# A transformer block on one core: three PSUM banks for the routed rows, first head's projections at other blocks, rope sums in two blocks, and another order on ScalarE before the first Silu

## The chip, the cores and the metric

The kernel runs on one core of a Trainium2 chip. Its engines work side by side, each from its own queue in order: TensorE (PE; its weight loads are PEld), VectorE (DVE), ScalarE (ACT), GpSimd (POOL) and SyncE (SP), which here only issues DMAs. They wait for one another through semaphores. The metric is the device time of one execution in microseconds; the time of a kernel is the median of its runs.

## The reference

One layer over 2048 tokens of width 128: a layer norm, attention with 16 heads of 64 (rope and a Fourier term added to q and k), and a feed-forward part with 64 routed experts (top 8 of a softmax, hidden 32 each) and 2 shared ones (hidden 256 each). The Silu of the feed-forward result gates the attention result, which is added to x.

```python
xn = _layernorm(x)
# attention
q, k, v = split(xn @ w_qkv.T, 3)                      # 16 heads of 64
fenc = fourier @ w_fproj.T + b_fproj
q = q * cos + rotate_half(q) * sin + fenc
k = k * cos + rotate_half(k) * sin + fenc
s = softmax(q @ k.T * scale) @ v @ w_out.T + b_out
# feed-forward
probs = softmax(xn @ router_w + router_b)
tw, ti = top_k(probs, 8); tw = tw / sum(tw)
routed = sum_e cw_e * (silu(xn @ W1_e + B1_e) @ W2_e + B2_e)
shared = sum_i silu(xn @ SW1_i + SB1_i) @ SW2_i + SB2_i
out = x + s * silu(routed + shared)
```

## The kernel before

**Tiling.** All is kept transposed, 128 channels on the partitions and tokens in four chunks of 512. The experts' hidden units stand in one row of 2560: 16 blocks of 128 for the routed experts, then 4 for the shared. A float32 product is made of three matmuls over high and low parts (`mm3`, L450 to L454). So a hidden block of one chunk, called a **row** here and numbered n, goes: `up` on TensorE into a bank of `ps_h` (three matmuls); Silu on ScalarE; for a routed row Silu in place in the bank (`silu_routed`) and `weigh` on VectorE (L1067), which reads the bank, multiplies by the routing weights `cwx` and writes `hid`; a high part `hid_hi` on ScalarE (L836, `high_weighed`), queued behind the next row's Silu; a low part `hid_lo` on GpSimd (L1281, `low_hidden`); and `down` on TensorE into `ps_y`, four rows later in its queue (DOWN = 4). `hid` has four places.

**Order.** Rows 0 to 15 are the shared ones. Rows 16 to 31 are the routed rows of chunk 0 (the first sweep, `up(0, j, SHARED + j)`, row j = 0 to 15 of it). Then come 48 mixed blocks, B = 0 to 47, with row n = 32 + B. All engines walk the same tables: in block B TensorE does `up`, then the block's side item on a bank of its own, then `down` (and the turn of a chunk's gate at j = 6 of each 16, and the two bias matmuls, b2, at j = 4). Side items are the head 0 projections `("proj", c)` at PROJ_BLOCK, its values `("v", i)` at V_BLOCK, and from MAX_BLOCK on one `("max", ...)` tile per block, of which each needs rotated q and k in `qm1` and `km1`.

**The way of a projected chunk.** TensorE's `proj`; VectorE's two products by cos and sin (L1033, L1035) in block B; SyncE's four swap DMAs; VectorE's `rope_add` (L1057, L1059) in B + 4; ScalarE's `high_part` in B + 6; GpSimd's `low_part` (L1291) in B + 7; then SyncE moves keys and queries (`move_keys`, L371 and L374: part 0 needs chunks 0 and 1, part 1 chunk 2, part 2 chunk 3). The first max tile waits for part 0, the ninth for part 1, the thirteenth for part 2. VectorE's product of chunk c waits for `low_part` of chunk c - 2, whose buffer it takes.

**Banks.** `ps_h` is four banks: (0,0) and (1,0) take the rows in turn, by n % 2; (0,1) and (1,1) take the side items in turn up to item RING (block 41), the later ones go to `ps_a`. `ps_a`, three banks, lies over `ps_y`'s chunks 0 to 2 and is free as their gates are done. The wait in `up` for a routed row is that `weigh` of row n - 2 is done:

```python
            def up(tc, j, n):
                if n >= 2:
                    pe.wait_ge(sil_ready, min(n - 1, SHARED))
                if n >= SHARED + 2:
                    pe.wait_ge(hid_ready, n - SHARED - 1)
```

**VectorE's other work in the sweep.** Between the `weigh` of rows: the split of the routing weights (`split_cw`, L1002 and L1004), bounds for scaling (`bound_part`, `bound_diagonal`, `bound_first`, `bound_second`, `bound_third`), `split_weights` (L1009, L1011), and four `chunk_scale` (L1081) in B0 to B3.

**The start.** ScalarE takes the Sqrt for the norm (L745), four Fourier encodings (L749), high parts of the shared w1 and w2, then high and fp16 parts of x for four chunks (`x_half`, L760, `x_half16`, L766), the four router logits' copies (L776), the high part of the routed w1 (L779), the Exp and the first Silu (L798). GpSimd makes the high part of the routed w2 (L1274) and all low parts.

Attention follows, eight head pairs, bound by hand-written orders of the same kind.

## Time and profile before

| | us |
|---|---|
| median of 3 runs | 1362.08 |
| lowest, highest | 1359.82, 1362.47 |
| the profiled execution | 1361.55 |
| its span | 1359.8 |
| TensorE busy in the span | 1314.7 (97%) |
| VectorE, ScalarE, GpSimd busy | 1194.9, 1202.0, 1153.4 |
| mean granted clock of TensorE | 0.993 |

The span is the time between the first and last instruction that the profile shows; the execution's own time is 1.75 us more. Times of trace rows are counted from the span's start. The row's brackets name how long the engine stood idle before it and what ended that.

### The profile page before, as it was taken

To read this page: it belongs to the slowest core of one execution; us is meant where nothing else is said; L and a number is where in the kernel's file an instruction comes from. 1 tells how busy PE (TensorE), PEld (TensorE's weight loads), DVE (VectorE), ACT (ScalarE), POOL (GpSimd) and SP (SyncE) were. 2 spreads that over 40 slices of the span, in tenths; PEclk is the share of its full clock that TensorE was granted. 3 is DMA by queue.
4 is the path that set the end of the run, shared out by engine and by line. 5 is a ranking of instruction groups with operands and counts; after the bars stand their busy time and mean duration, and the time that the engine had idled before them with its cause. 6 is when DMAs were issued, how large, how long until landed. Compare 5 with 4: busy or idle time off the path is not lost.

```text
span 1359.8 us, 41844 instructions
## 1 busy us (share of the span) xinstructions
PE 1314.7 (97%) x17363; PEld 862.5 (63%) x17363; DVE 1194.9 (88%) x2143; ACT 1202.0 (88%) x1916; POOL 1153.4 (85%) x1190
## 2 busy tenths in 40 slices
PE   6988999999999999999999999999999999999997
PEld 3766656666666666666666666666656666666665
DVE  6687789998989898988999898989898999989885
ACT  5866689999999989989999999998999899989987
POOL 5866779897989889888989798988988898979867
PEclk9999999999999999999999999999999999999999
DMA  6001102020212112120202020212112020203101
GB/s 198 37 12 32 40 17 69 14 71 6 51 31 52 32 35 52 25 59 17 69 17 67 9 63 18 53 30 48 39 32 52 18 69 18 67 10 74 33 2 32
DMA packets 38876, 56.82 MB, mean 42 GB/s; under 512 B 9184, under 2 KB 20864, under 8 KB 38016
## 3 DMA queue, kind: packets, MB, share of 16 engines
q1 hardware_dynamic: 38688, 54.16, 15.9%
q8 instruction: 137, 2.24, 0.7%
q14 instruction: 51, 0.42, 0.1%
HBM read 11.01 MB, written 1.05 MB: 9 GB/s over the span
## 4 chain that ended last, share of the span: by engine, by line
PE 66%; ACT 12%; DVE 10%; POOL 6%; issue 5%; DMA 1%; SPq 0%; POOLq 0%; ACTq 0%; DVEq 0%
PE ps_s L660 12%; PE ps_s L661 12%; PE ps_a L475 11%; PE ps_o L688 6%; PE ps_o L687 6%; PE ps_o L685 6%; ACT ph L865 5%; POOL pl L1319 3%; DVE max_p L1022 3%; ACT ps_s L876 3%; ACT pf L873 2%; PE ps_a L498 2%; DVE pl L1161 1%; DVE turn L1033 1%; PE ps_h L452 1%
## 5 line engine op out<-in xcount | busy, mean ns | idle before, releaser
L1319 POOL TENSOR_TENSOR pl<-pf,ph 128x512 f16<-128x512 f32 x640 | 731.0, 1161 | 106.7 <-ACT pf L873 102.9
L1022 DVE TENSOR_REDUCE max_p<-ps_a 128x1 f32<-128x512 f32 x1007 | 677.4, 682 | 84.9 <-PE ps_a L475 72.0
L865 ACT ACTIVATE ph<-ps_s 128x1024 f16<-128x1024 f32 x512 | 529.8, 1035 | 74.6 <-PE ps_s L661 67.9
L685 PE MATMUL ps_o<-v,ph 128*128 128x65 f16 x4096 | 447.0, 192 | 3.1 <-POOL pl L1319 2.2
L687 PE MATMUL ps_o<-v,ph 128*128 128x64 f16 x4096 | 447.5, 193 | 0.0
L688 PE MATMUL ps_o<-v,pl 128*128 128x65 f16 x4096 | 446.1, 192 | 0.0
L685 PEld LDWEIGHTS ps_o<-v,ph 128*128 128x128 f16 x4096 | 380.6, 96 | 69.1 <-POOL pl L1319 3.1
L687 PEld LDWEIGHTS ps_o<-v,ph 128*128 128x128 f16 x4096 | 376.6, 96 | 69.0 <-issue 0.3
L660 PE MATMUL ps_s<-qm,km 128*128 128x512 f16 x1024 | 387.9, 379 | 10.8 <-DVE pl L1161 9.9
L661 PE MATMUL ps_s<-qm,km 66*128 66x512 f16 x1024 | 389.9, 381 | 0.0
L475 PE MATMUL ps_a<-km,qm 128*128 128x512 f16 x1007 | 382.1, 379 | 0.0
L688 PEld LDWEIGHTS ps_o<-v,pl 128*128 128x128 f16 x4096 | 377.8, 98 | 0.0
L873 ACT ACTIVATE pf<-ps_s 128x512 f32<-128x512 f32 x640 | 374.0, 610 | 0.0
L1161 DVE TENSOR_TENSOR pl<-ps_s,ph 128x512 f16<-128x512 f32 x384 | 261.6, 681 | 17.8 <-ACT ps_s L876 14.8
L876 ACT ACTIVATE ps_s<-ps_s 128x512 f32<-128x512 f32 x384 | 239.4, 623 | 0.0
L475 PEld LDWEIGHTS ps_a<-km,qm 128*128 128x128 f16 x1007 | 98.9, 98 | 132.1 <-DVE max_p L1022 17.1
L660 PEld LDWEIGHTS ps_s<-qm,km 128*128 128x128 f16 x1024 | 99.4, 97 | 89.0 <-DVE pl L1161 34.3
L1281 POOL TENSOR_TENSOR hid_lo<-hid,hid_hi 128x512 fp32r<-128x512 f32 x80 | 106.8, 1345 | 37.4 <-ACT hid_hi L836 35.4
L661 PEld LDWEIGHTS ps_s<-qm,km 66*128 66x128 f16 x1024 | 98.9, 97 | 54.1 <-issue 0.2
L1299 POOL TENSOR_TENSOR turn<-turn,swapped 128x512 f32<-128x512 f32 x60 | 76.1, 1268 | 4.7
L1297 POOL TENSOR_TENSOR swapped<-swapped,fenc 128x512 f32<-128x512 f32 x60 | 76.2, 1271 | 1.0 <-DMA swapped<-turn 0.9
L1291 POOL TENSOR_TENSOR qk_lo<-turn,qk_hi 128x512 f16<-128x512 f32 x64 | 74.0, 1157 | 1.8 <-ACT qk_hi L791 1.8
(197 smaller groups left out, 1407.5 us busy)
## 6 DMA issues: line engine op xcount, KB each, us to landing
swapped<-turn SPq DMA_DIRECT2D x256, 64.0 KB, 2.1
km<-qk_hi SPq DMA_DIRECT2D x32, 128.0 KB, 2.3
qm<-qk_hi SPq DMA_DIRECT2D x32, 128.0 KB, 2.4
qm<-qk_lo SPq DMA_DIRECT2D x32, 128.0 KB, 2.4
km<-qk_hi SPq DMA_DIRECT2D x64, 64.0 KB, 2.0
qm<-qk_hi SPq DMA_DIRECT2D x16, 256.0 KB, 3.5
km<-qk_lo SPq DMA_DIRECT2D x16, 256.0 KB, 4.1
w_sb<-w SPq DMA_DIRECT2D x2, 1024.0 KB, 6.8
```

What stands on the lines that cost most here:

```text
L475: last = mm(dst, qm1[a][:, q0:q0 + P], km1[a][:, kc * 512:(kc + 1) * 512], start=True, stop=True)
L660: mm(dst, km1[a][:, kt], qm1[a][:, q], start=True, stop=False)
L661: last = mm(dst, km2[a][0:DH + 2, kt], qm2[a][0:DH + 2, q], start=False, stop=True)
L685: mm(dst[:, 0:OW], ph[:, L % 4, c], v_sb[a][:, kt, 0:OW], start=(kt == 0 and qt == 0), stop=False, skip_group_check=True)
L687: mm(dst[:, 0:DH], ph[:, L % 4, c], v_sb[a][:, kt, VW - DH:VW], start=False, stop=False, skip_group_check=True)
L688: last = mm(dst[:, 0:OW], pl[:, L % 4, c], v_sb[a][:, kt, 0:OW], start=False, stop=(kt == NT - 1), skip_group_check=True)
L865: nc.scalar.activation(ph[:, L % 4, :].rearrange("p (i q) -> p i q", i=2), ps_s[:, L % 2, :, :], ACT.Exp, scale=SCALE)\
L873: nc.scalar.activation(pf[:, n % PF, :], ps_s[:, L % 2, i, :], ACT.Exp, scale=SCALE).then_inc(exp_pool, 1)
L876: nc.scalar.activation(ps_s[:, L % 2, 0, :], ps_s[:, L % 2, 0, :], ACT.Exp, scale=SCALE).then_inc(exp_dve, 1)
L1022: V.tensor_reduce(max_p[:, U % 2, qt, kc:kc + 1], src, AX.X, ALU.max).then_inc(aux_free, 1)
L1161: V.tensor_tensor(pl[:, L % 4, 0:QC], ps_s[:, L % 2, 0, :], ph[:, L % 4, 0:QC], ALU.subtract).then_inc(pl_dve, 1)
L1319: G.tensor_tensor(pl[:, L % 4, c], pf[:, n % PF, :], ph[:, L % 4, c], ALU.subtract).then_inc(pl_pool, 1)
```

## The change

- **Banks.** Routed rows go through three banks, (1,0), (0,0), (0,1), and `up` waits for `weigh` of row n - 3. Side items have (1,1) alone up to the first max tile (item TWO), then `ps_a`'s first bank and (1,1) in turn up to RING. A table, BEFORE, holds which item had the bank last. The bound's transposed tile lies in (1,1) now.
- **Blocks.** Projections at 4, 9, 15, 21 instead of 4, 11, 18, 25; values at 6, 11, 17, 26 instead of 7, 14, 21, 28; max tiles from 23 instead of 22; the last split of routing weights at 12 instead of 9.
- **Rope.** The two sums of `rope_add` stand in B + 4 and B + 5; `high_part` is in B + 7, `low_part` in B + 8.
- **ScalarE's start.** Two encodings and the copy of w1s ahead of the Sqrt, two behind it; the high part of the routed w2 comes from GpSimd to ScalarE, ahead of `x_hi`; the fp16 parts of x are interleaved with the logits' copies.

The diff, cut to its core:

```diff
-PROJ_BLOCK = (4, 11, 18, 25)
-V_BLOCK = (7, 14, 21, 28)
-MAX_BLOCK = 22
+PROJ_BLOCK = (4, 9, 15, 21)
+V_BLOCK = (6, 11, 17, 26)
+MAX_BLOCK = 23
...
+TWO = len([it for work in AT_BLOCK[:MAX_BLOCK] for it in work])
...
+def item_bank(k):
+
+    if k < TWO:
+        return 3
+    return (0, 3)[(k - TWO) % 2] if k < RING else k % 3
+
+
+LAST_OF = [0, 0, 0, 0]
+BEFORE = []
+for _k in range(len(ORDER)):
+    BEFORE.append(LAST_OF[item_bank(_k)])
+    LAST_OF[item_bank(_k)] = _k + 1
...
         def aux_bank(k):
-
-            return ps_h[:, k % 2, 1, :] if k < RING else ps_a[:, k % 3, :]
-
-        def aux_before(k):
-
-            if k < RING:
-                return max(k - 1, 0)
-            return k - 2 if k >= RING + 3 else 0
+            return ps_h[:, 1, 1, :] if item_bank(k) == 3 else ps_a[:, item_bank(k), :]
+
+        def routed_bank(m):
+
+            return (ps_h[:, 1, 0, :], ps_h[:, 0, 0, :], ps_h[:, 0, 1, :])[m % 3]
...
+                if k == TWO:
+                    pe.wait_ge(gate_done, 1)
                 if k == RING:
                     pe.wait_ge(gate_done, 3)
-                if aux_before(k) > 0:
-                    pe.wait_ge(aux_free, on_dve(aux_before(k)))
+                if BEFORE[k] > 0:
+                    pe.wait_ge(aux_free, on_dve(BEFORE[k]))
...
             def up(tc, j, n):
 
-                if n >= 2:
-                    pe.wait_ge(sil_ready, min(n - 1, SHARED))
-                if n >= SHARED + 2:
-                    pe.wait_ge(hid_ready, n - SHARED - 1)
+                if n == SHARED:
+                    pe.wait_ge(sil_ready, SHARED)
+                elif 2 <= n < SHARED:
+                    pe.wait_ge(sil_ready, n - 1)
+                if n >= SHARED + 3:
+                    pe.wait_ge(hid_ready, n - SHARED - 2)
...
+                bank = routed_bank(n - SHARED) if n >= SHARED else ps_h[:, n % 2, 0, :]
...
         @block.scalar
         def _(act):
-            act.wait_ge(var_ready, 1)
-            nc.scalar.activation(rs[:, 1, :], rs[:, 0, :], ACT.Sqrt).then_inc(std_ready, 1)
             act.wait_ge(ld_four, 3 * DMA)
...
+            take_encoding(0)
+            take_encoding(1)
             act.wait_ge(ld_w1s, DMA)
             nc.scalar.activation(w1_hi[:, SH:], w1s_sb[:], ACT.Copy).then_inc(w1_high, 1)
+            act.wait_ge(var_ready, 1)
+            nc.scalar.activation(rs[:, 1, :], rs[:, 0, :], ACT.Sqrt).then_inc(std_ready, 1)
+            take_encoding(2)
+            take_encoding(3)
             act.wait_ge(ld_w2s, DMA)
             nc.scalar.activation(w2_hi[:, SH:], w2s_sb[:], ACT.Copy).then_inc(w2_high, 1)
...
+            act.wait_ge(ld_w2, DMA)
+            nc.scalar.activation(w2_hi[:, 0:SH], w2_sb[:], ACT.Copy).then_inc(w2_high, 1)
...
-                    if B - 6 in PROJ_BLOCK:
-                        high_part(PROJ_BLOCK.index(B - 6), 0, True)
+                    if B - 7 in PROJ_BLOCK:
+                        high_part(PROJ_BLOCK.index(B - 7), 0, True)
...
-                if B in (5, 9):
-                    split_cw(2 + B // 9)
+                if B in (5, 12):
+                    split_cw(2 + B // 12)
...
                 if B - 4 in PROJ_BLOCK:
-                    rope_add(PROJ_BLOCK.index(B - 4))
+                    rope_first(PROJ_BLOCK.index(B - 4))
+                if B - 5 in PROJ_BLOCK:
+                    rope_second(PROJ_BLOCK.index(B - 5))
...
-            pool.wait_ge(ld_w2, DMA)
-            G.tensor_copy(w2_hi[:, 0:SH], w2_sb[:]).then_inc(w2_high, 1)
...
-                if B - 7 in PROJ_BLOCK:
-                    low_part(PROJ_BLOCK.index(B - 7), 0)
+                if B - 8 in PROJ_BLOCK:
+                    low_part(PROJ_BLOCK.index(B - 8), 0)
```

VectorE's queue from B5's split of routing weights on, before (`hid` is `weigh`, `cw` the split, `v_0` the values' split, `swapped` and the second `turn1` the rope sums):

```order
L1002 CAST cw<-cwx 128x512
L1004 TENSOR_TENSOR cw<-cwx,cw 64x512
L1067 TENSOR_TENSOR hid<-ps_h,cwx 128x512 x2
L1072 COPY gate<-ps_y 128x512
L1040 CAST v_0<-ps_h 128x4x64
L1042 TENSOR_TENSOR v_0<-ps_h,v_0 128x4x64
L1067 TENSOR_TENSOR hid<-ps_h,cwx 128x512
L1057 TENSOR_TENSOR swapped<-swapped,fenc 128x512
L1059 TENSOR_TENSOR turn1<-turn1,swapped 128x512
L1067 TENSOR_TENSOR hid<-ps_h,cwx 128x512
L1002 CAST cw<-cwx 128x512
L1004 TENSOR_TENSOR cw<-cwx,cw 64x512
```

Both rope sums stand together, between two `weigh`, and a split of routing weights follows one `weigh` later. The same place in the change, from the values' split of B6 on:

```order
L1053 CAST v_0<-ps_h 128x4x64
L1055 TENSOR_TENSOR v_0<-ps_h,v_0 128x4x64
L1083 TENSOR_TENSOR hid<-ps_h,cwx 128x512
L1088 COPY gate<-ps_y 128x512
L1083 TENSOR_TENSOR hid<-ps_h,cwx 128x512
L1070 TENSOR_TENSOR swapped<-swapped,fenc 128x512
L1083 TENSOR_TENSOR hid<-ps_h,cwx 128x512
L1046 SCALAR_TENSOR_TENSOR turn1<-ps_h,rope_scale,cos_sb 128x512
L1048 SCALAR_TENSOR_TENSOR turn2<-ps_h,rope_scale,sin_sb 128x512
L1075 TENSOR_TENSOR turn1<-turn1,swapped 128x512
L1083 TENSOR_TENSOR hid<-ps_h,cwx 128x512 x2
```

The two rope sums no longer stand next to each other: a `weigh` is between them, and projection 1's products come ahead of the second; the second split of routing weights has left this stretch.

TensorE's queue around the first max tile, before, from the last matmul of B21's values (`w_lo,xh16`) through B21's `down` (`ps_y`) and B22's `up` (`ps_h<-x`) to the first tile (`km1_0,qm1_0`):

```order
L454 MATMUL ps_h<-w_lo,xh16 128x64
L452 MATMUL ps_y<-hid_hi,w2_hi 128x512
L453 MATMUL ps_y<-hid_hi,w2_lo 128x512
L454 MATMUL ps_y<-hid_lo,w2_hi 128x512
L452 MATMUL ps_h<-x_hi,w1_hi 128x512
L453 MATMUL ps_h<-x_hi,w1_lo 128x512
L454 MATMUL ps_h<-x_lo,w1_hi 128x512
L475 MATMUL ps_h<-km1_0,qm1_0 128x512
```

Values stand in the block before the tile. In the change, from the end of B22's `down` on:

```order
L583 MATMUL ps_y<-eye_sb,gate_t 128x128 x4
L464 MATMUL ps_h<-x_hi,w1_hi 128x512
L465 MATMUL ps_h<-x_hi,w1_lo 128x512
L466 MATMUL ps_h<-x_lo,w1_hi 128x512
L489 MATMUL ps_a<-km1_0,qm1_0 128x512
```

The first tile stands one block later, behind the gate's turn, and in `ps_a` instead of `ps_h`.

ScalarE's queue at the start, before:

```order
L745 ACT_TABLE_LOAD
L745 ACTIVATE rs<-rs 128x16
L749 ACTIVATE fenc<-ps_h,bf_sb 128x512 x4
L753 ACTIVATE w_hi<-w1s_sb 128x512
L755 ACTIVATE w_hi<-w2s_sb 128x512
L760 ACTIVATE x_hi<-ps_y 128x512 x2
L766 ACTIVATE xh<-ps_y 128x512
```

The Sqrt (`rs`) is first. In the change:

```order
L765 ACT_TABLE_LOAD
L765 ACTIVATE fenc<-ps_h,bf_sb 128x512 x2
L771 ACTIVATE w_hi<-w1s_sb 128x512
L773 ACT_TABLE_LOAD
L773 ACTIVATE rs<-rs 128x16
L765 ACTIVATE fenc<-ps_h,bf_sb 128x512 x2
L777 ACTIVATE w_hi<-w2s_sb 128x512
L779 ACTIVATE w_hi<-w_sb 128x2048
L783 ACTIVATE x_hi<-ps_y 128x512 x4
```

One table load more, the Sqrt's, stands in the queue, and the copy of the routed w2 ahead of `x_hi`.

## Rows read from the trace of the kernel before

**Rows 1.** Windows: stretch, length, busy us of each engine, clock, DMA share.

```profile
54.00:180.00 126.00, 112.45 (x514) 81.37 (x513) 101.64 (x157) 83.36 (x140) 89.58 (x73) 0.97 0.09 22
200.00:1340.00 1140.00, 1130.13 (x16320) 734.07 (x16317) 1030.13 (x1818) 1053.44 (x1682) 1001.90 (x1068) 1.00 0.16 40
```

**Rows 2.** Waits from 54 to 180 us: in total, times, longest.

```profile
PE ps_h L452 <- DVE hid L1067: 9.0, 7, 2.1
```

**Rows 3.** Timeline, TensorE: two `up` in a row; start, length.

```profile
78.99 0.39 PE L452 MATMUL ps_h<-x_hi,w_hi 128*128 128x512 f32 x1
...
80.38 0.39 PE L452 MATMUL ps_h<-x_hi,w_hi 128*128 128x512 f32 x1
```

**Rows 4.** Timeline, VectorE and TensorE, first sweep to block B4.

```profile
68.48 1.56 DVE L1002 CAST cw<-cwx 128x512 fp32r<-128x512 f32 x1
...
70.08 1.79 DVE L1004 TENSOR_TENSOR cw<-cwx,cw 64x512 fp32r<-64x512 f32 x1
...
72.73 0.47 PE L452 MATMUL ps_h<-x_hi,w_hi 128*128 128x512 f32 x1 [1.93 <-DVE hid L1067]
...
77.39 0.69 DVE L1067 TENSOR_TENSOR hid<-ps_h,cwx 128x512 f32<-128x512 f32 x1 [2.30 <-ACT ps_h L805]
...
89.79 0.47 PE L452 MATMUL ps_h<-x_hi,w_hi 128*128 128x512 f32 x1
...
92.06 0.68 DVE L1067 TENSOR_TENSOR hid<-ps_h,cwx 128x512 f32<-128x512 f32 x1
```

**Rows 5.** Timeline, blocks B4 to B18.

```profile
92.66 0.73 DVE L1033 SCALAR_TENSOR_TENSOR turn<-ps_h,rope_scale,cos_sb 128x512 f32<-128x512 f32 x1
...
100.10 0.43 DVE L1042 TENSOR_TENSOR v<-ps_h,v 128x256 f16<-128x256 f32 x1
...
101.04 1.74 DVE L1057 TENSOR_TENSOR swapped<-swapped,fenc 128x512 f32<-128x512 f32 x1
...
105.20 0.47 PE L452 MATMUL ps_h<-x_hi,w_hi 128*128 128x512 f32 x1 [2.09 <-DVE hid L1067]
...
117.44 0.47 PE L452 MATMUL ps_h<-x_hi,w_hi 128*128 128x512 f32 x1 [1.13 <-DVE hid L1067]
```

**Rows 6.** Line L1059, the second rope sum: shortest, median, longest in ns.

```profile
L1059 DVE TENSOR_TENSOR turn<-turn,swapped x4: 691/1648/1672, 102.8 to 146.3; 128x512 f32<-128x512 f32 x4
```

**Rows 7.** Timeline: moved keys, the first max tile, B24.

```profile
124.19 1.13 SPq L371 DMA_DIRECT2D km<-qk_hi  x2
...
128.46 0.46 PE L475 MATMUL ps_h<-km,qm 128*128 128x512 f16 x1 [2.94 <-DMA qm<-qk_lo]
...
133.49 0.39 PE L452 MATMUL ps_h<-x_hi,w_hi 128*128 128x512 f32 x1
```

**Rows 8.** Timeline, TensorE: B32, the thirteenth max tile, B47.

```profile
148.72 0.47 PE L452 MATMUL ps_h<-x_hi,w_hi 128*128 128x512 f32 x1 [1.43 <-DVE hid L1067]
...
157.70 0.38 PE L475 MATMUL ps_h<-km,qm 128*128 128x512 f16 x1 [1.54 <-DMA km<-qk_hi]
...
176.63 0.58 PE L452 MATMUL ps_h<-x_hi,w_hi 128*128 128x512 f32 x1
```

**Rows 9.** The chain that ended last: the gate's turn in B38.

```profile
162.48 0.89 PE ps_y L566 x8
```

**Rows 10.** Timeline of the start.

```profile
5.45 7.19 PE L504 MATMUL ps_h<-four_sb,wf_sb 32*128 32x512 f32 x8 [5.45 <-DMA four_sb<-four]
...
11.06 0.21 ACT L745 ACTIVATE rs<-rs 128x16 f32<-128x16 f32 x1 [9.06 <-DVE rs L944]
...
16.90 1.28 DVE L963 TENSOR_TENSOR x_lo<-ps_y,x_hi 128x512 fp32r<-128x512 f32 x2
...
25.28 1.90 ACT L779 ACTIVATE w_hi<-w_sb 128x2048 fp32r<-128x2048 f32 x1
...
29.57 1.28 ACT L798 ACT_TABLE_LOAD   x1
```

**Rows 11.** DMA issues: KB each, us from issue to landing (the routed w2).

```profile
w_sb<-w SPq DMA_DIRECT2D x1, 1024.0 KB, 5.8
```

More of the change, by code:

```diff
@@ L541, in up @@
             def up(tc, j, n):
-                if n >= 2:
-                    pe.wait_ge(sil_ready, min(n - 1, SHARED))
-                if n >= SHARED + 2:
-                    pe.wait_ge(hid_ready, n - SHARED - 1)
+                if n == SHARED:
[4 more added lines that the diff above has]
+                    pe.wait_ge(hid_ready, n - SHARED - 2)
                 c = slice(j * P, (j + 1) * P)
                 tok = bass.ts(tc, 512)
-                mm3(ps_h[:, n % 2, 0, :], w1_hi[:, c], w1_lo[:, c], x_hi[:, tok], x_lo[:, tok]).then_inc(h_ready, 1)
+                bank = routed_bank(n - SHARED) if n >= SHARED else ps_h[:, n % 2, 0, :]
+                mm3(bank, w1_hi[:, c], w1_lo[:, c], x_hi[:, tok], x_lo[:, tok]).then_inc(h_ready, 1)
             def down(tc, j, n):
@@ L612, in _ @@
                     pe.wait_ge(bound_ready, 1)
-                    nc.tensor.transpose(ps_h[0:5, 0, 1, 0:P], bound[:, 0:5], eye_sb[:]).then_inc(bound_turned, 1)
+                    nc.tensor.transpose(ps_h[0:5, 1, 1, 0:P], bound[:, 0:5], eye_sb[:]).then_inc(bound_turned, 1)
                 if j == 11:
@@ L743, in _, with take_encoding @@
         def _(act):
-            act.wait_ge(var_ready, 1)
-            nc.scalar.activation(rs[:, 1, :], rs[:, 0, :], ACT.Sqrt).then_inc(std_ready, 1)
             act.wait_ge(ld_four, 3 * DMA)
-            for c in range(4):
+            def take_encoding(c):
                 act.wait_ge(fenc_ready, c + 1)
@@ L750, in _ @@
                                      bias=bf_sb[:, 0:1]).then_inc(fenc_done, 1)
+            take_encoding(0)
+            take_encoding(1)
             act.wait_ge(ld_w1s, DMA)
             nc.scalar.activation(w1_hi[:, SH:], w1s_sb[:], ACT.Copy).then_inc(w1_high, 1)
+            act.wait_ge(var_ready, 1)
+            nc.scalar.activation(rs[:, 1, :], rs[:, 0, :], ACT.Sqrt).then_inc(std_ready, 1)
+            take_encoding(2)
+            take_encoding(3)
             act.wait_ge(ld_w2s, DMA)
             nc.scalar.activation(w2_hi[:, SH:], w2s_sb[:], ACT.Copy).then_inc(w2_high, 1)
-            def x_half(c):
+            act.wait_ge(ld_w2, DMA)
+            nc.scalar.activation(w2_hi[:, 0:SH], w2_sb[:], ACT.Copy).then_inc(w2_high, 1)
+            for c in range(4):
                 act.wait_ge(xt_ready, c + 1)
@@ L760, in x_half @@
                 nc.scalar.activation(x_hi[:, t], ps_y[:, t], ACT.Copy).then_inc(x_high, 1)
-            def x_half16(c):
-                act.wait_ge(x_split, c + 1)
-                t = slice(c * 512, (c + 1) * 512)
-                nc.scalar.activation(xh16[:, t], ps_y[:, t], ACT.Copy).then_inc(x16_high, 1)
-            x_half(0)
-            for c in range(1, 4):
-                x_half(c)
-                x_half16(c - 1)
-            x_half16(3)
             act.wait_ge(ld_rw, 2 * DMA)
@@ L803, in silu_routed @@
                 act.wait_ge(h_ready, n + 1)
-                bank = ps_h[:, n % 2, 0, :]
+                bank = routed_bank(n - SHARED)
                 nc.scalar.activation(bank, bank, ACT.Silu, bias=b1_sb[:, j:j + 1]).then_inc(sil_ready, 1)
@@ L1057, in rope_add, with rope_second @@
                 V.tensor_tensor(swapped[:, c % 2, :], swapped[:, c % 2, :], fenc[:, c * 512:(c + 1) * 512], ALU.add).then_inc(rope_a, 1)
+            def rope_second(c):
                 dve.wait_ge(rope_a, c + 1)
@@ L1066, in weigh @@
                 dve.wait_ge(low_ready, n - 3)
-                V.tensor_tensor(hid[:, j % 4, :], ps_h[:, n % 2, 0, :], cwx[:, t], ALU.mult).then_inc(hid_ready, 1)
+                V.tensor_tensor(hid[:, j % 4, :], routed_bank(n - SHARED), cwx[:, t], ALU.mult).then_inc(hid_ready, 1)
             def keep_gate(tc):
@@ L1096, in bound_diagonal @@
                 dve.wait_ge(bound_turned, 1)
-                link(V.tensor_reduce(bound[0:5, 5:6], ps_h[0:5, 0, 1, 0:P], AX.X, ALU.max))
+                link(V.tensor_reduce(bound[0:5, 5:6], ps_h[0:5, 1, 1, 0:P], AX.X, ALU.max))
                 V.tensor_scalar(diag[0:5, 0:5], eye_sb[0:5, 0:5], bound[0:5, 5:6], None, ALU.mult).then_inc(bound_diag, 1)
```

12 lines of the change are left out of this document (7 added, 5 removed).

## The prediction

> **What bounds the kernel now.** I read the table of windows first. Between 200 and 1340 us TensorE is busy 1130.1 of 1140 us; the order of work there, once the first two head pairs are fed, is the same in both programs. From 54 to 180 us, where the routed rows are computed and all moved instructions lie, it is busy 112.5 of 126 us and no other engine is full: VectorE 101.6, GpSimd 89.6, ScalarE 83.4 [rows 1]. That stretch, and the start ahead of it, are where a gain can come from, and since the attention that follows is bound by TensorE throughout, whatever is gained there should arrive at the end.
>
> Then the waits of that stretch: TensorE waits 9.0 us in seven places for `weigh` (the `hid` product on VectorE), since a routed row may overwrite its bank only when `weigh` has read it [rows 2]. An undisturbed block takes 80.38 - 78.99 = 1.39 us [rows 3], six matmuls at 0.23. In such a block Silu ends about 1.4 us after the block's start and `weigh` at 2.1. With two banks the bank is wanted at 2.8: slack 0.7 us. VectorE loses more than that wherever side work is queued: the split of the routing weights (1.56 and 1.79), so that TensorE stands still 1.93 us before 72.73 [rows 4]; the two rope operations of a chunk (1.74 for the first, 1.65 the median of the second), 2.09 us before 105.20 [rows 5, 6]. Two more stops of TensorE are for transfers: 2.94 us for `qm` at 128.46 [rows 7] and 1.54 us for `km` at 157.70 [rows 8].
>
> **Three banks, first sweep and blocks 0 to 3.** Block B4 starts at 89.79 now [rows 4]; I look for its new start. With three banks the bank is wanted 1.39 us later: slack 2.1. But a second path closes before: product, `hid_hi` copy (queued behind the next Silu), GpSimd 1.3, then `down` four blocks on; its slack is some 1.9 us, so the third bank buys 1.2 to 1.4 us of slack per disturbance, once, since ScalarE and GpSimd with 1.3 us of work for each 1.39 hardly catch up. Up to the split at 68.48 VectorE was the busy one and starts it at the same time; the bank of row 9 is free no sooner than 72.6 [rows 4]. TensorE, though, has done row 11's `up` by then, waits only about 1 us for the diagonal that VectorE makes next, and row 12 starts near 73.3. Its `weigh` comes near 75.1 where it came at 77.39: 2.3 us earlier. From there to `weigh` of B4 (92.06, ending 92.7) VectorE's queue is nearly unbroken: bound_second, bound_third, split_weights, four chunk scales. The whole chain moves forward by 2.1 to 2.3, to an end at 90.6. TensorE may now run three rows ahead of it instead of two, which is worth another 1.4: B4 starts near 86.3. **Term 1: -3.5 us** (bounds: -1.5 if the path over GpSimd holds it back everywhere, -4.5 if nothing but VectorE does). The first routed row must now wait for the Silu of the row just before it, since bank (1,0) is that row's: 0.2 us, taken into the term.
>
> **Blocks 4 to 23.** VectorE's queue from the end of `weigh` of B4 (90.6) to the end of projection 2's two products in B15: eleven `weigh` at 0.67, 7.4; three projections' pairs (B4, B9, B15; 0.73 each, overlapped, 1.33 a pair [rows 5]), 4.0; two V splits at 0.75 (two operations of 0.43, overlapped [rows 5]), 1.5; a gate copy 0.6; two splits of routing weights, which took 3.35 at 68.48 [rows 4] and would take 1.1 with nothing in the way: I take 5.3 for both; four rope operations, 1.74 and 1.65 where they met GpSimd's work, 0.69 where not [rows 6]: 6.3; 0.4 for one wait on ScalarE. Sum 25.5, so 116.1. TensorE's own work to there is shorter, and the banks let it run only three rows ahead.
> Here the change also **adds a wait**. Up to B23 everything for the first head goes through one bank, (1,1), where two alternated. So V of B6, B11 and B17 waits for the projection's products two blocks before (B4, B9, B15), which had a bank of their own. Behind that wait stand the block's `down` and the next `up`. In undisturbed blocks it has 0.7 us to spare. At B6 I find 1.0 and at B11 1.5 us of waiting, both of which TensorE would have spent waiting for `weigh` soon after; at B17 it reaches V at 113.2 and waits until 116.1, and this one is paid. Then V (0.45, an estimate from 768 columns at 0.23 per 512) and `down` 0.7: B18 starts at 117.2, against 117.44 in the trace [rows 5]; all of term 1 is gone again at that point, but projection 2 is already done, and the split of routing weights is three blocks later than before.
> From B18 TensorE sets the pace: B18 to B23 are 6 x 1.39, plus b2 0.47, projection 3 0.7, the gate turn 0.89 [rows 9], one max tile 0.23, 10.6 in all: B24 starts at 128.0 where it started at 133.49 [rows 7]. In between lies the largest single thing, **the moved keys**: now the four transfers of keys start at 124.19, as soon as chunk 1's low_part is done, and the first max tile, called four blocks after low_part's block, goes at 128.46, 4.3 us later [rows 7]. In the change the distance is six blocks (B17 to B23). By my times low_part ends near 121.7, keys land near 126.0, and TensorE reaches the tile at 126.9: no wait, 0.9 to spare. **Terms 1 and 2 together -5.5 us, so term 2 is -2.0** (bounds: +2.0 if every VectorE operation of this kind is stretched to 1.74 or more; -5.0 if none is, when TensorE's own work from B4, 20 x 1.39 and 6.9 of side work, 34.7 us, becomes the bound).
>
> **Blocks 24 to 46.** From 133.49 to the start of B47 at 176.63 are 43.1 us [rows 7, 8]. Gone: 1.6 at B32 (idle 1.43 and a slow restart) and the 1.54 for `km` at B36 [rows 8], since chunk 3 has its low_part at B29, seven blocks ahead, instead of B32; projection 3 less a max tile, 0.45. Added: chunk 3's sums lie in B25 and B26 beside a max tile and V. VectorE then has 2.6 and 3.1 us for blocks of 1.62 and falls 2.4 behind; a max tile's bank is wanted after two blocks, which gives 1.2 to 1.6: 1.0 us lost near B29. **Term 3: -2.8** (bounds -1.8 and -3.8).
>
> **The start.** The Sqrt moves behind two encodings and the copy of w1s, so a table load of 1.28 stands before it [rows 10]. Encoding 1 is ready at about 9.1 (the fourth of eight passes between 5.4 and 11.6), copy and load end near 11.7, against 11.06 for the Sqrt now: +0.7 on the way to `xn`. The copy of w2 (1.90, as for w1) comes to ScalarE ahead of `x_hi`. Its load lands 5.8 us after its issue [rows 11], which begins at 8.7, at 14.5, so the copy ends at 16.4. In the trace VectorE takes the first `x_lo` at 16.90 [rows 10], after `xn`; in the change it would be 17.7; `x_hi` at 16.5 to 17.1 is in time. Against these 0.8 us: the first logits' copy no longer queues behind the last two fp16 copies, and the logits go through TensorE and ScalarE interleaved. I bring the w1 copy to 24.9, now 25.28, and the first Silu to 30.5, now 30.85 [rows 10]. GpSimd loses a copy of 1.9 but then waits for w1 all the same. **Term 0: -0.2** (bounds -0.8 and +1.5, the latter if w2 lands two us later).
> The row shows a table load as 1.28 us and the next Silu right behind it [rows 10]. The Trainium skill, "ScalarE: Activation LUTs", What ACT_TABLE_LOAD costs, adds a drain of about 1.38 us to each switch; by that the Sqrt would be 1.4 us later still and the forecast some 1.4 us higher. No row here shows such a drain.
> The rope sums in two blocks cost the same VectorE time; only their place differs, and the two halves never leave VectorE more than 1.7 us behind at once. The same addition on the same shape takes 0.69 at best and 1.65 in the median [rows 6]. The Trainium skill, "SBUF — State Buffer", Who interferes with whom, says that a VectorE operation with two SBUF inputs, or in a two-port mode, and a GpSimd operation exclude each other for the whole instruction; the trace agrees so far as both lengths occur, 0.69 and 1.65. By that rule a denser stream on GpSimd makes more of them long.
>
> **Sum:** -0.2 - 3.5 - 2.0 - 2.8 = -8.5 us. The profiled execution took 1361.55 (span 1359.8), the median is 1362.08, so 1353.0 to 1353.6; I say 1353.5.
>
> **Rivals.**
> Less gain: the third bank only hands TensorE's wait from `weigh` to `down`, which waits for GpSimd. For it: GpSimd's 1.3 per 1.39 and its idle behind ScalarE. Against it: its slack of 1.9 exceeds the waits seen but one. Term 1 shrinks to -1.5 and the one-bank waits cost 1 more: 1356.5. Chance 0.17.
> More gain: VectorE's SBUF operations fall into GpSimd's pauses. Term 2 becomes -5.0 and term 3 -3.8: 1349.5. For it: where GpSimd pauses, such an operation takes its 0.69 [rows 6]. Against it: with fewer stops GpSimd pauses less. Chance 0.13.
> No change, the sweep's gain eaten at V2: the time stays within 2.7 us of now if VectorE lags at B17 about 6 us more than I find. Chance 0.05.
> Slower: the one bank itself. Each of V0, V1, V2 waits for VectorE's lag less 0.7 us, with `down` and `up` behind it. I pay 2.9 us for one place. To be slower by 2.7 us the three places together must cost 11.2 more, 3.7 each, so a lag of over 5 us at each of them; the longest lag in the trace is about 3.3 us (behind the split of routing weights). Chance 0.03. That the change does not do what it says I leave out: the order of the instructions shows it.
>
> **Numbers.** The forecast (gain 6 to 11 us) has 0.62. The range 1350.0 to 1358.0 holds it, most of the first rival and a part of the second. A measurement tells 0.2%, 2.7 us, from no change: faster 0.92, same 0.05, slower 0.03.
>
> **What would show it.** In the profile after: the first Silu near 30.7; TensorE's waits for `weigh` in the first sweep gone but for one at the diagonal; B4 near 86.3; V2's first matmul waiting 2 to 4 us for VectorE's projection product near 116; no wait for `qm` at the first max tile nor for `km` at the thirteenth; B24 near 128, B47 near 168; and the attention 8.5 us earlier and equally long. Wrong would be a wait on the keys that remains, `down` waiting on `hid_lo` where `up` waited on `weigh`, or ScalarE idle at 14 to 18 us for longer than 1 us in its wait for w2.

## The result, and the profile after

| | before | after |
|---|---|---|
| median, us | 1361.57 (4 runs) | 1348.82 (4 runs) |
| lowest, highest | 1359.82, 1362.47 | 1348.50, 1349.51 |
| the profiled execution | 1361.55 | 1348.50 |
| its span | 1359.8 | 1346.7 |
| mean granted clock | 0.993 | 0.996 |

The ratio is 0.9908, 95% interval 0.9896 to 0.9921: 12.5 us less (12.8 by the medians), where 8.5 were forecast and 1350.0 was the lower end of the range. Less time was right; the size was not. The kernel before has one run more here than ahead of the prediction, so its median differs. A profile shows one execution of a kernel, and a median all of them; for the changed kernel the profiled one is the shortest of the four.

Windows of the changed kernel, in the columns of [rows 1]:

```profile
56.00:165.00 109.00, 106.42 (x509) 78.83 (x509) 95.48 (x155) 81.68 (x138) 92.06 (x72) 1.00 0.11 26
187.00:1327.00 1140.00, 1129.75 (x16299) 733.61 (x16298) 1029.60 (x1817) 1053.25 (x1681) 1002.27 (x1067) 1.00 0.17 39
```

The windows are set by hand, so their lengths are no measurement; their idle time is: TensorE idles 2.6 us in this stretch, where it idled 13.5 in [rows 1], with nearly the same number of matmuls. The attention is as it was (1129.8 busy of 1140).

TensorE's waits in the changed kernel from 56 to 170 us (in total, times, longest):

```profile
PE ps_h L464 <- DVE turn L1048: 2.0, 2, 1.1
PE ps_h L464 <- ACT hid L811: 0.2, 1, 0.2
PE ps_h L464 <- DVE hid L1083: 0.2, 1, 0.2
PE ps_a L489 <- DVE max_p L1035: 0.2, 1, 0.2
```

The 9.0 us of [rows 2] behind `weigh` are 0.2. There is no wait for `qm` or `km`, and none for GpSimd. The new entry, 2.0 us behind VectorE's projection product, is the one-bank wait that the change adds. A fourth entry, 0.2 us behind `max_p`, is a max tile's bank at B29.

I split both profiled executions at the starts of the first `up` of the sweep (row 16), of B4, B24 and B47:

| stretch | before | after | difference | forecast |
|---|---|---|---|---|
| to row 16 | 53.98 | 56.18 | +2.2 | -0.2 (the start) |
| row 16 to B4 | 35.81 | 29.98 | -5.8 | -3.5 |
| B4 to B24 | 43.70 | 37.11 | -6.6 | -2.0 |
| B24 to B47 | 43.14 | 39.64 | -3.5 | -2.8 |
| B47 to the end | 1183.2 | 1183.8 | +0.6 | 0 |

The timeline of the changed kernel at these and other places that answer to [rows 4, 5, 7, 8]:

```profile
70.12 0.42 DVE L1015 CAST cw<-cwx 128x512 fp32r<-128x512 f32 x1
70.57 1.67 DVE L1017 TENSOR_TENSOR cw<-cwx,cw 64x512 fp32r<-64x512 f32 x1
...
86.16 0.39 PE L464 MATMUL ps_h<-x_hi,w_hi 128*128 128x512 f32 x1
...
89.78 0.68 DVE L1083 TENSOR_TENSOR hid<-ps_h,cwx 128x512 f32<-128x512 f32 x1
...
91.83 0.20 PE L464 MATMUL ps_h<-w_hi,xh 128*128 128x64 f16 x1 [0.90 <-DVE turn L1048]
...
110.72 0.74 DVE L1048 SCALAR_TENSOR_TENSOR turn<-ps_h,rope_scale,sin_sb 128x512 f32<-128x512 f32 x1
...
111.51 0.20 PE L464 MATMUL ps_h<-w_hi,xh 128*128 128x64 f16 x1 [1.07 <-DVE turn L1048]
...
112.66 0.39 PE L464 MATMUL ps_h<-x_hi,w_hi 128*128 128x512 f32 x1
...
117.29 1.13 SPq L383 DMA_DIRECT2D km<-qk_hi  x2
...
122.35 0.39 PE L489 MATMUL ps_a<-km,qm 128*128 128x512 f16 x1
...
123.27 0.39 PE L464 MATMUL ps_h<-x_hi,w_hi 128*128 128x512 f32 x1
...
162.91 0.58 PE L464 MATMUL ps_h<-x_hi,w_hi 128*128 128x512 f32 x1
```

B4 starts at 86.16, where 86.3 was forecast, although the start is two microseconds late. VectorE reaches the end of projection 2's products at 111.46, where 116.1 was forecast. The values of B6 and B17 wait 0.90 and 1.07 us for the projection's products. Keys leave at 117.29 and the first max tile is taken 5.1 us later without a wait.

The start of the changed kernel, ScalarE (compare [rows 10]):

```profile
10.77 1.28 ACT L773 ACT_TABLE_LOAD   x1
12.07 0.21 ACT L773 ACTIVATE rs<-rs 128x16 f32<-128x16 f32 x1
...
16.21 1.91 ACT L779 ACTIVATE w_hi<-w_sb 128x2048 fp32r<-128x2048 f32 x1 [2.26 <-DMA w_sb<-w]
...
32.74 0.69 ACT L811 ACTIVATE hid<-ps_h,b_sb 128x512 f32<-128x512 f32 x1
```

and its load of the routed w2, in the columns of [rows 11]:

```profile
w_sb<-w SPq DMA_DIRECT2D x1, 1024.0 KB, 7.5
```

The Sqrt starts 1.0 us later than before, right behind its table load. ScalarE then idles 2.26 us for w2, which took 7.5 us to land instead of 5.8, and the first Silu is at 32.74 instead of 30.85. An idle time of over 1 us at this place was one of the prediction's signs of being wrong.

### The profile page after: what moved, and what is told of

It reads as the page before. It is cut to its first block, busy times and chain, and to the rows that moved or that the text cites. A ratio compares the mean times of both kernels' runs of the same rounds, so it can differ in the third digit from the quotient of the medians.

```text
span 1346.7 us, 41783 instructions
## 1 busy us (share of the span) xinstructions
PE 1310.6 (97%) x17363; PEld 860.3 (64%) x17363; DVE 1190.6 (88%) x2143; ACT 1204.7 (89%) x1918; POOL 1156.1 (86%) x1189
## 3 DMA queue, kind: packets, MB, share of 16 engines
HBM read 11.01 MB, written 1.05 MB: 9 GB/s over the span
## 4 chain that ended last, share of the span: by engine, by line
PE 66%; ACT 12%; DVE 9%; POOL 6%; issue 4%; DMA 1%; SPq 1%; POOLq 0%; ACTq 0%; DVEq 0%
PE ps_s L677 12%; PE ps_s L678 12%; PE ps_a L489 11%; PE ps_o L705 6%; PE ps_o L704 6%; PE ps_o L702 6%; ACT ph L878 5%; DVE max_p L1035 3%; POOL pl L1335 3%; ACT ps_s L889 3%; ACT pf L886 2%; PE ps_a L512 2%; DVE pl L1179 2%; DVE turn L1046 2%; PE ps_h L464 1%
## 5 line engine op out<-in xcount | busy, mean ns | idle before, releaser
L1297 POOL TENSOR_TENSOR hid_lo<-hid,hid_hi 128x512 fp32r<-128x512 f32 x80 | 110.0, 1390 | 18.2 <-ACT hid_hi L849 16.2
## 6 DMA issues: line engine op xcount, KB each, us to landing
km<-qk_hi SPq DMA_DIRECT2D x32, 128.0 KB, 2.3
qm<-qk_hi SPq DMA_DIRECT2D x32, 128.0 KB, 2.4
qm<-qk_lo SPq DMA_DIRECT2D x32, 128.0 KB, 2.4
```

## The experiments

Two questions were open. Which part carries the 12.5 us? And why was VectorE 4.5 us quicker through B4 to B15 than summed? All ratios are to the kernel before. Every difference inside a kernel is read from its one profiled execution.

**Three banks alone.** The changed kernel with the old blocks, the old rope sums and the old start:

```diff
-PROJ_BLOCK = (4, 9, 15, 21)
-V_BLOCK = (6, 11, 17, 26)
-MAX_BLOCK = 23
+PROJ_BLOCK = (4, 11, 18, 25)
+V_BLOCK = (7, 14, 21, 28)
+MAX_BLOCK = 22
...
-                if B in (5, 12):
+                if B in (5, 9):
...
-                if B - 5 in PROJ_BLOCK:
-                    rope_second(PROJ_BLOCK.index(B - 5))
+                    rope_second(PROJ_BLOCK.index(B - 4))
```

> The kernel before with one part of the change: three banks for the routed rows, one bank for the side items up to the first max tile. Blocks of projections and values, rope sums together, and the start are as before. Theory A (the third bank carries most of the gain, since it lets TensorE pass VectorE's pile-ups, and the moved keys give the rest): the start of B4 moves from 89.8 to about 84 (the changed kernel gained 5.8 us between row 16 and B4, and this one does not lose 1.9 at the start); the wait for the keys at B22 (2.9 us) stays or grows, because TensorE arrives earlier but so do the keys; total 5 to 8 us less than before. Rival R (the third bank only hands the wait on, the block table is what counts): B4 at 88 or later, total within 2 us of before.

Measured: 1355.40, ratio 0.9960 (0.9945 to 0.9975), 5.4 us less. Row 16 at 54.48, B4 at 84.46. The first max tile of this kernel:

```profile
121.02 0.57 PE L489 MATMUL ps_a<-km,qm 128*128 128x512 f16 x1 [4.43 <-DMA qm<-qk_lo]
```

Theory A holds, though the interval (3.4 to 7.5 us less) goes beyond its 5 to 8. The sweep is 5.8 us shorter, and of it 1.5 us are given back at the tile: its wait has grown from 2.94 [rows 7] to 4.43.

**The block table alone.** The kernel before with the new blocks (two banks each, rope sums together, old start).

```diff
-PROJ_BLOCK = (4, 11, 18, 25)
-V_BLOCK = (7, 14, 21, 28)
-MAX_BLOCK = 22
+PROJ_BLOCK = (4, 9, 15, 21)
+V_BLOCK = (6, 11, 17, 26)
+MAX_BLOCK = 23
...
-                if B in (5, 9):
-                    split_cw(2 + B // 9)
+                if B in (5, 12):
+                    split_cw(2 + B // 12)
```

> The kernel before with one part of the change: projections at blocks 4, 9, 15, 21, values at 6, 11, 17, 26, max tiles from 23, the last split of routing weights at 12. Two banks for the rows and two for the side items, rope sums together, the start as before. Theory A: B4 stays at 89.8; no wait for the keys at the first max tile (2.9 us now) nor at the thirteenth (1.5); the stops of TensorE behind the rope sums stay; total 3 to 6 us less than before. Rival R: 7 us or more less.

Measured: 1354.30, ratio 0.9952 (0.9934 to 0.9971), 6.5 us less, half a microsecond past the end of what Theory A allowed and as much short of Rival R's 7; the interval, 3.9 to 9.0 us, holds both. The key waits are gone, and TensorE still stops for `weigh` five times between B8 and B28. B4 at 88.93.

**Two banks in the changed kernel.** Only the banks undone.

```diff
-            return (ps_h[:, 1, 0, :], ps_h[:, 0, 0, :], ps_h[:, 0, 1, :])[m % 3]
+            return (ps_h[:, 0, 0, :], ps_h[:, 1, 0, :])[m % 2]
...
-    if k < TWO:
-        return 3
-    return (0, 3)[(k - TWO) % 2] if k < RING else k % 3
+    if k < RING:
+        return 3 + k % 2
+    return k % 3
...
-                if n >= SHARED + 3:
-                    pe.wait_ge(hid_ready, n - SHARED - 2)
+                if n >= SHARED + 2:
+                    pe.wait_ge(hid_ready, n - SHARED - 1)
```

> The changed kernel with banks as before: two for the routed rows, two in turn for the side items; blocks, rope sums in two blocks and the start as changed. Theory A: the stops of TensorE for weigh come back in the first sweep, B4 near 91.5 instead of 86.2; total 5 to 8 us more than the changed kernel. Rival R (the block table and the split of the rope sums carry the gain): less than 3 us more.

Measured: 1351.07, ratio 0.9938 (0.9914 to 0.9961), that is 4.1 us more than the changed kernel by the ratios, with intervals that overlap, and 2.3 by the medians. By the ratios that lies between both expectations, by the medians in Rival R's; its four runs spread from 1348.80 to 1354.01, and the profile is of the shortest. In it, row 16 to B4 takes 34.31 us against 29.98, 4.3 more. Not all of this is the bank: the split of routing weights in the sweep took 3.32 us here and 2.09 in the changed kernel. The kernel with the new start alone, below, has two banks and a split of 2.09 like the changed kernel's, and takes 33.07. So at equal splits the third bank is worth 3.1 us, and the longer split 1.2. B4 to B24 takes 36.2 against 37.1: where side items have two banks of their own, the waits at B6 and B17 do not exist. The third bank takes from one place and gives at another.

**The new start alone.**

```diff
-            act.wait_ge(var_ready, 1)
-            nc.scalar.activation(rs[:, 1, :], rs[:, 0, :], ACT.Sqrt).then_inc(std_ready, 1)
...
+            take_encoding(0)
+            take_encoding(1)
...
+            act.wait_ge(ld_w2, DMA)
+            nc.scalar.activation(w2_hi[:, 0:SH], w2_sb[:], ACT.Copy).then_inc(w2_high, 1)
```

> The kernel before with one part of the change: ScalarE's new order at the start, with the high part of the routed w2 on ScalarE ahead of x_hi. Theory: the first Silu comes 1.5 to 2.2 us later (ScalarE stands idle for the w2 load until about 16.2 us, and Sqrt is 1 us later behind its table load), and the time is 1 to 2 us longer than before. Rival, the forecast's own term: first Silu 0.2 us earlier, time the same within 0.5 us.

Measured: 1360.15 (10 runs), ratio 0.9988 (0.9979 to 0.9998), so 0.8 us less by the medians and 0.3 to 2.9 by the interval; the first Silu at 30.23, 0.6 us earlier than before, in the profile of the shortest of the ten. My theory after the result fell; the sign of the forecast's term stands, and its size of -0.2 is if anything too small. In this run the load took 5.2 us to land; in the other eleven experiments it took 4.9 to 5.9, and 5.8 in the kernel before. The 7.5 us of the changed kernel's profile stands alone among fourteen profiled executions. Whether its other three executions, which took up to 1.0 us longer, had it too is not known.

**The old start in the changed kernel; w2's copy on GpSimd; w2's copy behind `x_hi`.** Three ways to take the risk of that load away.

```diff
+            act.wait_ge(var_ready, 1)
+            nc.scalar.activation(rs[:, 1, :], rs[:, 0, :], ACT.Sqrt).then_inc(std_ready, 1)
+            act.wait_ge(ld_four, 3 * DMA)
+            for c in range(4):
...
+            pool.wait_ge(ld_w2, DMA)
+            G.tensor_copy(w2_hi[:, 0:SH], w2_sb[:]).then_inc(w2_high, 1)
```

> The changed kernel with ScalarE's and GpSimd's start as before (Sqrt first, w2's high part on GpSimd). Theory: first Silu near 30.9 instead of 32.7, everything after it 1.9 us earlier, time 1.5 to 2 us less than the changed kernel. Rival: the two microseconds come back in the shared rows, where TensorE waits for other things; time the same within 0.5 us.

> The changed kernel with the high part of the routed w2 back on GpSimd; ScalarE's order otherwise as changed. Theory (of the 1.9 us lost, the larger part is ScalarE's idle time for the w2 load and the 1.9 us copy ahead of x_hi, about 1 us is the Sqrt): first Silu about 31.3 to 32.0, time about 1 us less than the changed kernel. Rival (it is the Sqrt alone): first Silu within 0.3 of 32.7.

> The changed kernel with ScalarE's copy of the routed w2 behind the four x_hi copies instead of ahead of them. Theory: x_hi starts as soon as its transposes are there, the copy fills ScalarE's pause of 1.4 us before the first logits, and the first Silu comes 0.5 to 1.5 us earlier than 32.7. Rival: the 1.9 us copy now delays the first logits' copy by as much as it delayed x_hi, first Silu within 0.3 of 32.7.

The second has only the last two lines; the third moves the two ScalarE lines behind the loop over `x_hi`. Measured: 1347.52, 1348.27 and 1347.92, ratios 0.9906, 0.9907 and 0.9906, each with an interval of about 0.0018 to both sides. First Silu at 30.84, 30.82 and 31.42. The first Silu came as expected in the first (near 30.9) and the third (31.2 to 32.2), and earlier than the 31.3 to 32.0 of the second. But it is compared with one late load, and with an ordinary load the new start alone gave 30.23. The gains by the medians, 1.3, 0.6 and 0.9 us, are within the intervals; the whole time neither shows nor refutes the 1.5 to 2 and the 1 us expected of the first two.

**The rope sums together.** The changed kernel, both sums in B + 4.

```diff
-                if B - 5 in PROJ_BLOCK:
-                    rope_second(PROJ_BLOCK.index(B - 5))
+                    rope_second(PROJ_BLOCK.index(B - 4))
```

> The changed kernel with the two rope sums of a chunk back in one block, B + 4 (the rest as changed). Theory P (two operations with SBUF operands back to back each wait for one of GpSimd's, whose next operation gets in between them, while a weigh between them leaves GpSimd room): the second sum takes 1.6 us in the median instead of 1.1, the pair 3.0 to 3.4 us of VectorE instead of 2.0 to 2.2, and the time is 1 to 3 us longer than the changed kernel. Rival Q (splitting only spreads the same VectorE time): median of the second sum unchanged within 0.2, and less than 0.7 us longer, since three banks hide it.

Measured: 1349.88, ratio 0.9918 (0.9903 to 0.9933), 1.1 us over the changed kernel by the medians and within the intervals. But the durations are clear. The second sum (shortest, median, longest in ns), first together, then as changed:

```profile
L1075 DVE TENSOR_TENSOR turn<-turn,swapped x4: 1540/1654/1666, 96.3 to 128.2; 128x512 f32<-128x512 f32 x4
```

```profile
L1075 DVE TENSOR_TENSOR turn<-turn,swapped x4: 930/1110/1647, 100.2 to 129.7; 128x512 f32<-128x512 f32 x4
```

The first sums are alike in both (median 0.89 and 0.88). So the median second sum directly behind the first costs 1.65, as in [rows 6], and 1.1 with a `weigh` between them. It is a shift in odds and no rule: the fourth second sum takes 1.65 in the changed kernel too, `weigh` or not. Over all profiles but that of the next experiment, of 20 second sums right behind the first 17 took 1.54 us or more and three 0.69; of 32 apart from it eight did, the fourth in each kernel, and the others took 0.68 to 1.20. From the end of B4's `weigh` to projection 2's products VectorE needs 22.6 us here and 21.0 in the changed kernel, and B4 to B24 takes 38.7 instead of 37.1. The pairs together were 2.4 to 3.2, shorter than I had expected. Rival Q's unchanged median is refuted, and Theory P's lengths are borne out in the main; what it is worth in whole time is about 1 us and not resolved.

**GpSimd's operation half as long.** The low part of the routed rows for 256 of 512 columns; the rest of it is left out.

```diff
-                G.tensor_tensor(hid_lo[:, j % 4, :], hid[:, j % 4, :], hid_hi[:, j % 4, :].bitcast(F32), ALU.subtract)\
+                c = slice(0, 256) if j >= 4 else slice(0, 512)
+                G.tensor_tensor(hid_lo[:, j % 4, c], hid[:, j % 4, c], hid_hi[:, j % 4, c].bitcast(F32), ALU.subtract)\
```

> The changed kernel, but GpSimd's low parts of the routed rows are made for 256 of 512 columns only (the other half of the low part is left out). Theory P (a VectorE operation with SBUF operands and a GpSimd operation exclude each other for a whole operation): with GpSimd's operation half as long, the split of the routing weights and the rope sums shrink from up to 1.66 to at most 1.1, most of them to 0.7, and the time falls by 1 to 4 us. Rival (their length is their own, set by the operands): the same lengths as in the changed kernel, 0.93 to 1.66.

Measured: 1344.86 (2 runs), ratio 0.9879 (0.9860 to 0.9898). Its timeline beside two of GpSimd's operations, and its second sums:

```profile
99.99 1.04 POOL L1298 TENSOR_TENSOR hid_lo<-hid,hid_hi 128x256 fp32r<-128x256 f32 x1 [0.87 <-ACT hid_hi L849]
...
100.46 1.12 DVE L1017 TENSOR_TENSOR cw<-cwx,cw 64x512 fp32r<-64x512 f32 x1
...
102.14 1.16 POOL L1308 TENSOR_TENSOR qk_lo<-turn,qk_hi 128x512 f16<-128x512 f32 x1
102.21 1.63 DVE L1070 TENSOR_TENSOR swapped<-swapped,fenc 128x512 f32<-128x512 f32 x1
```

```profile
L1075 DVE TENSOR_TENSOR turn<-turn,swapped x4: 674/675/681, 96.4 to 125.3; 128x512 f32<-128x512 f32 x4
```

The two subtractions of the routing weights that took 1.67 and 1.66 take 1.11 and 1.12 here; the one of B5 went the other way, from 0.69 to 1.11, and the first stayed at 0.69. All second sums take 0.68, where they took 0.93 to 1.65. Of the first sums two lie above the 1.1 that I had set as the most: one took 1.26, and one 1.63, beside the low part of q and k, which was left whole. So VectorE's longest operations shrink with GpSimd's (0.55 us less, where GpSimd's operation takes 0.74 instead of 1.28), and the rival, that the lengths are the operation's own, falls. That most of them would shrink to 0.7 did not come true outside the second sums: from the end of B4's `weigh` to projection 2's products VectorE needs 21.5 us, no less than the changed kernel's 21.0. The 4.0 us less against the changed kernel also hold GpSimd's own relief.

**Side items in two banks from block 8 on.** With the measurement of the two waits in hand I tried what would beat the change: at B7 chunk 0's gate is copied and `ps_a`'s first bank is free, so the alternation can start there. Once also with w2's copy behind `x_hi`.

```diff
-V_BLOCK = (6, 11, 17, 26)
+V_BLOCK = (8, 11, 17, 26)
...
-TWO = len([it for work in AT_BLOCK[:MAX_BLOCK] for it in work])
+TWO = len([it for work in AT_BLOCK[:8] for it in work])
```

> The changed kernel with side items alternating between two banks from block 8 on and the first values at block 8; the start as changed. Theory: no wait of TensorE for the projection products, 2 to 3 us less from B4 to B24 than the changed kernel's 37.1 us. Rival: TensorE waits for weigh instead, less than 0.7 us gained.

> The changed kernel with two further edits: side items alternate between ps_a's first bank and (1,1) from block 8 on instead of 23 (chunk 0's gate is done at block 7), and the first values stand at block 8 instead of 6; the w2 copy of ScalarE stands behind x_hi. Theory (of the added waits for VectorE's projection products 1.1 us are paid at B6 and 1.1 to 2.1 at B17): those waits are gone, B24 comes 2 to 3 us sooner after B4 than in the changed kernel (37.1 us there), time 1.5 to 3 us less than the changed kernel's 1348.8. Rival (VectorE's lag then stops TensorE at the banks of the rows instead): less than 0.7 us.

Measured: 1344.96, ratio 0.9882 (0.9868 to 0.9895), the lowest median of a kernel with the whole computation; and 1346.24, ratio 0.9894 (0.9877 to 0.9910), with the w2 copy moved. B4 to B24 takes 36.4 us in both, 0.7 less than 37.1, not 2 to 3. B17's wait is gone (block 1.97 instead of 3.08 us), but at B8 TensorE now waits for the gate copy itself, 1.02 and 0.97 us:

```profile
93.19 0.20 PE L464 MATMUL ps_a<-w_hi,xh 128*128 128x64 f16 x1 [1.02 <-DVE gate L1088]
```

The first is 3.9 us under the changed kernel by the medians and 3.5 by the profiled spans. Of the 3.5, 2.4 are there at row 16 already, where both kernels have the same program: w2 landed in 5.2 us instead of 7.5. Only 0.7, between B4 and B24, are shown for the edit. The second kernel's whole time, 2.6 us less, lies in its expected 1.5 to 3, but not for the expected reason: that is luck.

**The first values at block 10.** To avoid that wait:

```diff
-V_BLOCK = (8, 11, 17, 26)
+V_BLOCK = (10, 11, 17, 26)
```

> As ring_early (side items alternate between two banks from block 8 on), but the first values stand at block 10 instead of 8, so that the first item that needs ps_a's bank is the projection of block 9, by when VectorE has copied chunk 0's gate. Theory (the 1.0 us wait for that copy at block 8 is the last one paid between B4 and B24): no wait of TensorE for the gate copy, B4 to B24 about 35.4 us instead of 36.4, time 0.5 to 1 us less than ring_early's 1344.96. Rival: VectorE's lag at B9 to B11, where a projection's products, a rope sum and two splits of values now follow each other, stops TensorE for a row's bank instead; 36.4 us or more and no gain.

Measured: 1345.62, ratio 0.9882 (0.9866 to 0.9899), no gain. The wait for the gate copy is gone, B4 to B24 takes 35.7 us, 0.8 less than in ring_early and near the 35.4 expected; the whole time shows nothing of this, and the spread of either kernel's runs (1.7 and 1.9 us) is larger than the 0.5 to 1 us expected.

## Why the prediction was wrong, point by point

**The start (term 0, -0.2).** For an ordinary load the term has the right sign and is rather small: -0.6 measured at the first Silu in the kernel with this part alone. In the changed kernel's profile the load landed at 16.2 us, the case that the bound of +1.5 stood for; the first Silu came 1.9 later, and row 16 2.2 later, beyond that bound. The Sqrt came at 12.07, where 11.7 was said. The table load shows 1.28 us with the Sqrt 0.02 behind it; the further drain of 1.38 us that the Trainium skill's "ScalarE: Activation LUTs", What ACT_TABLE_LOAD costs, adds to a switch is not to be seen here.

**Three banks (term 1, -3.5).** -5.8 measured between row 16 and B4, and the mechanism was right. About 3.1 is the third bank, from the kernel with two banks and an equal split, within the bounds of 1.5 to 4.5 and near the 3.5. Another 1.2 is the split of the routing weights, 3.35 us in the profile of before and 2.09 here, which I took for fixed. The last 1.5 is TensorE's clock in the profile of before. After an idle time of 1.93 us ahead of row 27, its clock fell:

```profile
74.00:77.60 3.60, 3.60 (x10) 2.56 (x9) 0.90 (x2) 1.82 (x4) 1.90 (x2) 0.53 0.02 5
```

Granted was 0.53, near the lower of its two levels, 1.2 GHz; rows 27 and 28 took 2.28 and 2.59 us. In two other kernels with the same 1.93 us of idle time, the changed one with two banks and the one with the block table alone, they took 1.87 and 1.50. My rival, that the third bank only hands the wait on to `down` and GpSimd, is refuted: no wait of TensorE for `hid_lo` in the stretch. That B4 started at 86.16, where I had said 86.3, was luck: the start was 2.4 us later than forecast, and the sweep 2.3 us shorter.

**Blocks 4 to 23 (term 2, -2.0).** This is the step that failed. I summed VectorE's queue from B4's `weigh` to projection 2's products as 25.5 us, to 116.1; it took from 90.46 to 111.46, 21.0 us. The error is in one line of the sum: eight operations that read and write only SBUF, the two splits of routing weights (two operations each) and four rope sums, taken at 5.3 + 6.3 = 11.6 us. In the trace of before the same eight took 10.2 us (4.3 and 5.9), so 1.4 of the error was already in my reading of it. In the changed kernel they took 7.1 (3.4 and 3.7), here with one of GpSimd's operations among them:

```profile
92.30 0.63 DVE L1015 CAST cw<-cwx 128x512 fp32r<-128x512 f32 x1
...
92.97 0.69 DVE L1017 TENSOR_TENSOR cw<-cwx,cw 64x512 fp32r<-64x512 f32 x1
...
93.12 1.69 POOL L1297 TENSOR_TENSOR hid_lo<-hid,hid_hi 128x512 fp32r<-128x512 f32 x1 [0.47 <-ACT hid_hi L849]
...
97.46 0.68 DVE L1070 TENSOR_TENSOR swapped<-swapped,fenc 128x512 f32<-128x512 f32 x1
...
100.17 0.93 DVE L1075 TENSOR_TENSOR turn<-turn,swapped 128x512 f32<-128x512 f32 x1
...
104.15 0.42 DVE L1015 CAST cw<-cwx 128x512 fp32r<-128x512 f32 x1
...
104.60 1.66 DVE L1017 TENSOR_TENSOR cw<-cwx,cw 64x512 fp32r<-64x512 f32 x1
...
106.91 1.05 DVE L1070 TENSOR_TENSOR swapped<-swapped,fenc 128x512 f32<-128x512 f32 x1
...
108.48 1.05 DVE L1075 TENSOR_TENSOR turn<-turn,swapped 128x512 f32<-128x512 f32 x1
```

I wrote that the rope sums in two blocks "cost the same VectorE time; only their place differs". They do not: in this stretch the second sums took 0.93 and 1.05 us, and 1.67 and 1.54 in the kernel that has them right behind the first. The `weigh` between them reads one of its two operands from PSUM and takes 0.67 to 0.69 us in every profile. But the order is only a part: with the sums together the same queue takes 22.6 us, so the order explains 1.6 of the 4.5. The other 2.9 lie in the splits and the first sums, which were also shorter than I had them. The largest single piece is B5's split, 1.32 us against 3.21 in the trace of before, and here GpSimd's pauses count: the second operation of the split starts at 92.97, inside the 0.47 us in which GpSimd idles ahead of 93.12; in the trace of before the first one starts 0.02 us behind one of GpSimd's. B5's split took 1.32 to 1.34 us in every other profile with three banks and GpSimd's work whole, and 2.07 to 3.21 in the four with two banks. Between the changed kernel and the same with two banks it is 1.32 against 2.08; that the third bank moves it into a pause is my reading of these numbers and not shown by an experiment of its own.

With the queue 4.5 us shorter, the wait of B17's values fell from 2.9 to 1.07, and B18 started at 112.66 instead of 117.2. What followed from there was right: B18 to B24 took 10.6 us as summed, the keys were in time, and TensorE set the pace. The rule of the Trainium skill's "SBUF — State Buffer" that I cited (Who interferes with whom: the two engines exclude each other for a whole instruction) was the right one to reason from, and the experiment with the shorter GpSimd operation agrees with it (1.67 to 1.11 us). My conclusion from it, that a denser GpSimd makes more of them long, did not hold here: GpSimd was busy 92.1 of 109 us where it had been busy 89.6 of 126 [rows 1], and the operations were shorter. What stands directly ahead of each one, and where GpSimd's pauses fall, decided.

**Blocks 24 to 46 (term 3, -2.8).** -3.5 measured. Both losses of before are gone as said; the new one, expected as 1.0 us near B29, was 0.3 (B29 took 1.93 instead of 1.62). By my own items the term should have read -2.6, and not -2.8: 1.6, 1.54 and 0.45 gone, 1.0 added.

**The sum.** Errors of +2.4, -2.3, -4.6, -0.7 and +0.6 us add up to -4.6. The largest is VectorE's; the start's hides half of it in the profiled execution. Two more slips: 117.2 and 10.6 give 127.8 for B24, where I wrote 128.0. And the bound of -5.0 for term 2 does not follow from its own words: 34.7 us from B4 to B24, against 43.7 in the trace of before, is -9.0. The -6.6 measured lies between the two. With -9.0 the range would have had to reach down to about 1346.5; it ended at 1350.0, near the 1350.6 that -5.0 gives.

The "more gain" rival, at 1349.5 us with a chance of 0.13, came nearest in time and named a part of the cause: B5's split did fall into a pause of GpSimd. It did not name the other part, that the rope sums no longer stood back to back, and it did not foresee the 1.5 us of clock in the trace of before.

## What to carry to other kernels

In these kernels the length of a VectorE operation that reads and writes only SBUF while GpSimd works is not a property of the operation: the rope sums took 0.67 to 1.83 us. Sum such a queue with both lengths, let the bounds span them, and look at what stands beside each. It can pay to put an operation that reads PSUM between two of them; here it lowered the median second sum from 1.65 to 1.1 us. A further bank takes away the stops behind the engine that frees it, here 3.1 us in the sweep; look up whose bank it was, since the wait can move to those who now share one.
